# One step of a token scan: gate on ScalarE, a reordered delta-rule head, and centred columns in a PSUM bank of their own

**Profile.** The page is one execution under the profiler, slowest core; times in us unless marked ns, Lnnn a source line. Parts: engine busy times, 40 slices in busy tenths (PEclk is TensorE's granted clock), DMA queues, the critical chain, the costliest instruction groups (busy, mean ns, idle before and its releaser), DMA issues. The chain is left out here.

```text
span 5918.8 us, 93574 instructions
## 1 busy us (share of the span) xinstructions
PE 3429.7 (58%) x27262; PEld 2479.3 (42%) x27263; DVE 3324.3 (56%) x12593; ACT 1423.8 (24%) x5880; POOL 539.3 (9%) x629
## 2 busy tenths in 40 slices
PE   6772006996335656656565666656565768217860
PEld 4541004774223444444344444444444546205650
DVE  3335423553545878788687878868786444531111
ACT  2221002332222222222222222222222154102220
POOL 0000570001650000000000000000000000030012
PEclk8885558998665555555555555555555577558985
DMA  5102113223220010100101010010101100003431
GB/s 167 34 0 72 46 49 93 78 78 104 88 77 21 17 29 16 29 18 15 31 17 31 15 31 17 15 32 15 31 16 41 43 3 0 1 29 113 133 107 30
DMA packets 357823, 263.66 MB, mean 45 GB/s; under 512 B 92452, under 2 KB 310741, under 8 KB 355349
## 3 DMA queue, kind: packets, MB, share of 16 engines
q1 hardware_dynamic: 341031, 225.31, 13.5%
q0 software_dynamic: 16384, 33.59, 1.9%
HBM read 161.64 MB, written 97.62 MB: 44 GB/s over the span
## 5 line engine op out<-in xcount | busy, mean ns | idle before, releaser
L1444 PE MATMUL banks<-scan_prod_e,scan_same_b 128*128 128x64 f32 x1728 | 402.2, 425 | 104.7 <-DVE scan_prod_e L1663 104.1
L1444 PEld LDWEIGHTS banks<-scan_prod_e,scan_same_b 128*128 128x128 f32 x1728 | 378.1, 330 | 180.0 <-DVE scan_prod_e L1663 180.0
L1505 PE MATMUL banks<-ident,scan_aK 32*64 32x16 f32 x512 | 50.7, 272 | 418.7 <-DVE scan_aK L1663 418.7
L1469 PE MATMUL banks<-ident,scan_no 32*16 32x32 f32 x2048 | 77.5, 230 | 364.8 <-DVE scan_no L1794 363.2
L2053 POOL MEMSET mha_head<- 128x8 f32 x1 | 0.1, 105 | 2979.1 <-POOLq L80 2979.1
L1511 PEld LDWEIGHTS banks<-scan_w2K_T,scan_base_p 128*64 128x64 f32 x4096 | 229.1, 224 | 49.1 <-ACT scan_w2K_T L1617 36.9
L1511 PE MATMUL banks<-scan_w2K_T,scan_base_p 128*64 128x2 f32 x4096 | 240.0, 247 | 0.0
L1505 PEld LDWEIGHTS banks<-ident,scan_aK 32*64 32x64 f32 x512 | 37.2, 199 | 448.8 <-DVE scan_aK L1663 428.0
L1469 PEld LDWEIGHTS banks<-ident,scan_no 32*16 32x16 f32 x2048 | 43.1, 101 | 420.8 <-issue 417.0
L2525 DVE COPY experts_y<-banks 128x256 f32<-128x256 f32 x64 | 27.2, 425 | 327.3 <-PE banks L2483 327.3
L842 PE MATMUL banks<-w_up,experts_xT 128*128 x576 | 209.4, 445 | 0.3 <-DVE experts_xT L881 0.3
(11 more groups left out here) (629 smaller groups left out, 9459.8 us busy)
## 6 DMA issues: line engine op xcount, KB each, us to landing
scan_in_rep<-record SPq DMA_DIRECT2D x524, 64.2 KB, 1.9
experts_w<-in_L_ffn_w_dram SPq DMA_DIRECT2D x128, 256.0 KB, 2.9
experts_x<-dispatched SPq DMA_DIRECT2D x288, 64.0 KB, 1.8
results<-experts_y SPq DMA_DIRECT2D x288, 64.0 KB, 1.6
dispatched<-attn_zeros SPq DMA_DIRECT2D x1, 16384.0 KB, 59.9
record<-scan_in_rec SPq DMA_DIRECT2D x8, 1028.0 KB, 4.1
dispatched<-attn_zeros SPq DMA_DIRECT2D x1, 8192.0 KB, 88.1
scan_keep_all<-keep SPq DMA_DIRECT2D x8, 1024.0 KB, 5.2
```

Of the source, the lines that this page charges most:

```text
L1444: mm = pe.matmul(A_, same_b[:, :], prod_e[:, i, :], start=i == 0, stop=i == last - 1)
L1469: mm = pe.matmul(OT_[32 * j:32 * j + DH, :], no[B * j:B * j + B, :], core.ident[B * j:B * j + B, B * j:B * j + B], start=True, stop=True)
```

**Starting point.**

- median of 3 runs: 5935.27 us (5905.52 to 6092.53)
- profiled execution: 5920.5 us, span 5918.8 us
- TensorE (PE) busy: 3429.7 us, 58%
- VectorE (DVE) busy: 3324.3 us, 56%
- ScalarE (ACT) busy: 1423.8 us, 24%
- scan steps: first softmax 1831.8 us, last 4530.0 us (128 steps)
- granted TensorE clock, 3300 to 4000 us: 0.51
- DVE, PE, ACT busy in these 700 us: 550.55, 427.09, 188.14 us

**Computes.**

```python
B, N, SD, H, NH, DH = 32, 64, 128, 64, 4, 16
def step(carry, tok):
    slots, St = carry
    q = tok @ sb_wq + sb_bq
    a = softmax(einsum('bd,bnd->bn', q, slots) / scale, -1)
    read = einsum('bn,bnd->bd', a, slots)
    slot_out = read @ sb_wo + sb_bo
    wr = tok @ sb_ww + sb_bw
    g = sigmoid(a)[..., None]
    slots = (1 - g) * slots + g * (a[..., None] * wr[:, None, :])
    xh = tok @ p_win + p_bin
    ba = softmax((xh @ b_wq + b_bq) @ b_keys.T / scale, -1)
    xh = xh + einsum('bn,bnd->bd', ba, slots) @ bp_w + bp_b
    for l in range(2):
        qkv = xh @ dn_wqkv[l] + dn_bqkv[l]
        qh, kh, vh = heads of qkv
        kh = kh / (norm(kh) + 1e-06)
        beta = sigmoid(xh @ dn_wbeta[l] + dn_bbeta[l])
        Sk = einsum('bhij,bhj->bhi', St[l], kh)
        Sl = St[l] + (beta[..., None] * (vh - Sk))[..., None] * kh[:, :, None, :]
        o = einsum('bhij,bhj->bhi', Sl, qh)
        xh = _ln(xh + o @ dn_wo[l] + dn_bo[l], dn_lng[l], dn_lnb[l])
    g2 = sigmoid(ba)[..., None]
    slots = (1 - g2) * slots + g2 * (ba[..., None] * xh[:, None, :] @ sup_w + sup_b)
    return (slots, St), slot_out + xh @ op_w + op_b
```

**Change tried.** Head products: `dv` is formed as `rk*S k - v` straight from the sum, without `vb = beta*v`; `beta` moves into `rb`, which now scales `kn` and `rkq`. Gate: `omg = exp(-ln(1 + exp(a)))` in three ScalarE instructions, in place of one there and an add and a reciprocal on VectorE; the product `prod_a` moves into the place of those two. Bank: the centred columns `R1_` of layer one go from bank 2 to bank 7, as products of their own (64 columns), and the rest of bank 2 (113 columns) follows them. The products of `first` and `eighth` move from behind `xoT`'s product to ahead of `aK`'s, after `rstd2_ready`. Those into bank 7 from `first` and `xhT` stand behind the copy of the turned pair (`base_n_ready`).

```diff
--- before.py
+++ after.py
@@ -1209,7 +1209,7 @@
     Z = ScanShapes
     N, H, J, DH, CH, SD = Z.N, Z.H, Z.J, Z.DH, Z.CH, Z.SD
     LOADS = 11 + Z.L * (9 * J)
-    PER = 770
+    PER = 706
     QB = 3 * DH + 1
     NC = 2 + 2 * CH // J
     KEEP, DELTA = 0, 1
@@ -1274,7 +1274,6 @@
         qkv = sb("qkv", [P, 3 * DH + 1])
         gates, small, inverse = sb("gates", [P, 2]), sb("small", [P, 2]), sb("inverse", [P, 2])
         ssq, kq, rkq, rb = (sb(n, [P, 1]) for n in ("ssq", "kq", "rkq", "rb"))
-        vb = sb("vb", [P, DH])
         state = [sb(f"state{l}", [P, DH, DH]) for l in range(Z.L)]
         mprod, msum = sb("mprod", [P, 2, DH, DH]), sb("msum", [P, 2, DH])
         kn, dv = sb("kn", [P, DH]), sb("dv", [P, DH])
@@ -1287,8 +1286,8 @@
         names = ("w_loaded", "consts_ready", "w_ready", "pool_chain", "turned", "sup_T_ready", "sup_bp_in_psum", "sup_bp_ready", "base_in_psum", "base_first",
                  "rows_loaded", "coefs_stored", "coefs_loaded", "keep_stored", "keep_loaded", "pairs_loaded", "l0_stored", "l0_loaded", "row_stored", "u_stored", "reads_stored",
                  "outer_done", "base_ready", "q_chunk_ready", "l0_in_psum", "l0_copied", "base_p_in_psum", "base_p_ready",
-                 "part_ready", "early_ready", "nmax_ready", "exp_ready", "rden_ready", "E_ready", "aK_ready", "aK_in_psum", "a_T_ready",
-                 "w2K_ready", "w2K_in_psum", "w2K_T_ready", "kap_ready", "xhT_in_psum", "xhT_ready", "xs_ready", "xoT_in_psum", "xoT_ready", "qkv_in_psum", "e2_in_psum", "qkv_ready", "eb_ready", "ssq_ready",
+                 "part_ready", "early_ready", "nmax_ready", "exp_ready", "rden_ready", "omg_ready", "aK_ready", "aK_in_psum", "a_T_ready",
+                 "w2K_ready", "w2K_in_psum", "w2K_T_ready", "kap_ready", "xhT_in_psum", "xhT_ready", "xs_ready", "xoT_in_psum", "xoT_ready", "qkv_in_psum", "r1_in_psum", "e2_in_psum", "qkv_ready", "eb_ready", "ssq_ready",
                  "nrm_ready", "no_ready", "no_seen", "oT_in_psum", "oT_ready", "r2_in_psum", "var2_ready", "rstd1_ready", "rstd2_ready", "mult_ready", "v_read",
                  "pads_ready", "turned_w", "w_oT_ready", "right_ready", "mixed", "turn_ready", "mixed_x", "mixed_b", "doubled", "mixed_o", "from_ready",
                  "u_in_psum", "row_p_ready", "u_ready", "coefs_done", "snapped", "reads_done",
@@ -1299,7 +1298,7 @@
         bank = core.bank
         XT_, XO_, U_ = bank[6][:, 0:B], bank[0][0:H, 32:32 + B], bank[0]
         E_, A_, T_ = bank[1][:, 0:QB], bank[1][:, 64:64 + N], bank[7][:, 0:P]
-        E2_, R1_, V_ = bank[2][:, 0:QB], bank[2][:, QB:QB + H], bank[2][:, QB + H:QB + 2 * H]
+        E2_, R1_, V_ = bank[2][:, 0:QB], bank[7][:, 256:256 + H], bank[2][:, QB:QB + H]
         OT_, R2_ = bank[5][:, 0:B], bank[5][:, 64:64 + H]
         AK = bank[3][:, 256:512].rearrange("p (t b) -> p t b", t=CH)
         WK_ = bank[1][:, 128:128 + B]
@@ -1444,16 +1443,10 @@
                         mm = pe.matmul(A_, same_b[:, :], prod_e[:, i, :], start=i == 0, stop=i == last - 1)
                     mm.then_inc(S["early_ready"], 1)
 
-                def rows_of_xo(c, t, tau):
+                def rows_of_xo(t, tau):
                     j = tau % J
                     pe.wait_ge(S["xs_ready"], t + 1)
                     pe.matmul(XO_, xs[0:B, :], core.ident[0:B, 0:B], start=True, stop=True).then_inc(S["xoT_in_psum"], 1)
-                    if tau == 0:
-                        pe.wait_ge(S["base_p_ready"], c * 2 + 3)
-                    for h in range(2):
-                        pe.matmul(XT_[H * h:H * h + H, :], in_rep[tau % 4][:, Z.XH:Z.XH + H], eighth[:, :], start=True, stop=False)
-                    for b in range(J):
-                        pe.matmul(bank[2][B * b:B * b + B, 0:QB + 2 * H], first[:, :], from_b[:, b, :], start=True, stop=False)
                     pe.wait_ge(S["w2K_ready"], t + 1)
                     for h in range(2):
                         mm = pe.matmul(WK_[64 * h:64 * h + 64, :], w2K[0:B, :], alternate[:, h, :], start=True, stop=True)
@@ -1500,11 +1493,18 @@
                     pe.wait_ge(S["a_T_ready"], c + 1)
                     for tau in range(CH):
                         t = c * CH + tau
+                        if tau == 0:
+                            pe.wait_ge(S["base_p_ready"], c * 2 + 3)
+                        pe.wait_ge(S["rstd2_ready"], t + 1)
+                        for h in range(2):
+                            pe.matmul(XT_[H * h:H * h + H, :], in_rep[tau % 4][:, Z.XH:Z.XH + H], eighth[:, :], start=True, stop=False)
+                        for j in range(J):
+                            pe.matmul(bank[2][B * j:B * j + B, 0:QB + H], first[:, :], from_b[:, j, 0:QB + H], start=True, stop=False)
                         pe.wait_ge(S["aK_ready"], t + 1)
                         for h in range(2):
                             mm = pe.matmul(AK[64 * h:64 * h + 64, tau, :], aK[0:B, :], core.ident[0:B, h:B:2], start=True, stop=True)
                         mm.then_inc(S["aK_in_psum"], 1)
-                        rows_of_xo(c, t, tau)
+                        rows_of_xo(t, tau)
                         pe.wait_ge(S["w2K_T_ready"], t + 1)
                         for p in range(B // 2):
                             half = slice(H * (p % 2), H * (p % 2) + H)
@@ -1521,13 +1521,21 @@
                             mm = pe.matmul(bank[1][B * j:B * j + B, 0:QB], xhT[:, :], w_q0[:, j, :], start=True, stop=True)
                         mm.then_inc(S["qkv_in_psum"], 1)
                         for j in range(J):
-                            pe.matmul(bank[2][B * j:B * j + B, 0:QB + 2 * H], xhT[:, :], from_x[:, j, :], start=False, stop=False)
+                            pe.matmul(bank[2][B * j:B * j + B, 0:QB + H], xhT[:, :], from_x[:, j, 0:QB + H], start=False, stop=False)
                         read_pair(tau)
                         pe.wait_ge(S["base_n_ready"], t + 1)
                         pe.transpose(T_, base_T[:, 2 * tau:2 * tau + 2, :].rearrange("d b n -> d (b n)"), core.ident[:, :]).then_inc(S["turned_pair"], 1)
+                        pe.wait_ge(S["base_n_ready"], t + 2)
+                        for j in range(J):
+                            pe.matmul(bank[7][B * j:B * j + B, 256:256 + H], first[:, :], from_b[:, j, QB + H:], start=True, stop=False)
+                        for j in range(J):
+                            pe.matmul(bank[7][B * j:B * j + B, 256:256 + H], xhT[:, :], from_x[:, j, QB + H:], start=False, stop=False)
                         turn_out(t, 0)
                         for j in range(J):
-                            mm = pe.matmul(bank[2][B * j:B * j + B, 0:QB + 2 * H], oT[:, :], from_o[:, j, :], start=False, stop=True)
+                            mm = pe.matmul(bank[7][B * j:B * j + B, 256:256 + H], oT[:, :], from_o[:, j, QB + H:], start=False, stop=True)
+                        mm.then_inc(S["r1_in_psum"], 1)
+                        for j in range(J):
+                            mm = pe.matmul(bank[2][B * j:B * j + B, 0:QB + H], oT[:, :], from_o[:, j, 0:QB + H], start=False, stop=True)
                         mm.then_inc(S["e2_in_psum"], 1)
                         if tau < CH - 1:
                             early(t + 1, live(tau + 1))
@@ -1592,7 +1600,7 @@
                     act.copy(mult[:, 1:2], in_rep[tau % 4][:, Z.ZS:Z.ZS + 1]).then_inc(S["mult_ready"], 1)
 
                 with act.Fori(0, Z.CHUNKS) as c:
-                    step.enter(c, CH * 5)
+                    step.enter(c, CH * 7)
                     act.copy(q_chunk[:, :, 0:CH], qT_all[:, :, bass.ds(c * CH, CH)]).then_inc(S["q_chunk_ready"], 1)
                     take_a_T(c)
                     take_multipliers(c, 0)
@@ -1606,7 +1614,9 @@
                         act.wait_ge(S["nmax_ready"], t + 2)
                         act.activation(e_a[:, :], logits[:, :], ACT.Exp, bias=nmax[:, :], accum_out=den[:, :]).then_inc(S["exp_ready"], 1)
                         act.wait_ge(S["rden_ready"], t + 1)
-                        act.activation(E[:, :], e_a[:, :], ACT.Exp, scale=rden[:, :]).then_inc(S["E_ready"], 1)
+                        step(act.activation(E[:, :], e_a[:, :], ACT.Exp, scale=rden[:, :]))
+                        step(act.activation(E[:, :], E[:, :], ACT.Ln, bias=1.0))
+                        act.activation(omg[:, :], E[:, :], ACT.Exp, scale=-1.0).then_inc(S["omg_ready"], 1)
                         slot, j = late((tau - 1) % CH)
                         jq = slice(B * j, B * j + B)
                         before, jb = own((tau - 1) % CH)
@@ -1645,7 +1655,7 @@
                             act.wait_ge(S["oT_in_psum"], t * 2 + l + 1)
                             act.copy(oT[:, :], OT_).then_inc(S["oT_ready"], 1)
                             if l == 0:
-                                act.wait_ge(S["e2_in_psum"], t + 1)
+                                act.wait_ge(S["r1_in_psum"], t + 1)
```

(21 more changed lines are left out.)

**Outcome.** The kernel now needs 2.9% less time.

| | kernel before | kernel after |
|---|---|---|
| median | 5925.31 us (5905.52 to 6092.53, 4 runs) | 5748.91 us (5743.58 to 5756.79, 4 runs) |
| ratio after to before, 95% interval | | 0.9714 [0.968, 0.9748] |
| profiled execution | 5920.5 us | 5743.6 us |
| scan, first to last softmax (`rden` to `rden`, 127 steps) | 2698.2 us | 2533.7 us |
| span ahead of the scan, and behind it | 1832.2 and 1388.4 us | 1833.2 and 1374.9 us |

What follows compares the result with a forecast made beforehand. Bound by 128 serial steps of about 21 us, a DVE, ACT and PE relay with no engine full; 0.69 + 0.15 + 0.30 = 1.14 us a step, 146 us off 5935 us, gives about 5787 us, range 5745 to 5828.

Steps and rivals of the forecast that it cites:

- The main cause: Gate to layer zero: w2K's product, finished input at 3304.60, starts near 3304.66 instead of 3305.36; xhT and first qkv follow 0.7 us earlier.
- The gate: Stretch to layer zero's first qkv: three ACT operations end about when DVE's reciprocal did; gain 0.69 us a step.
- VectorE's room: Ahead of the first qkv: no DVE idle time with ten live groups; prod_a, 0.75 us, moved into the gate's wait, compensates.
- The heads: Chain of operations without vb: 0.15 us a layer; layer zero's counts in all steps, layer one's is lost with ten live groups.
- Layer one's variance: Wait for 177-column products, 0.82 us, becomes 0.44 us with 64 columns, so rstd1 comes 0.38 us earlier.
- What was given back: Behind layer one, `early` holds PE: layer one's 0.53 us counts in 9 steps of 16, 0.30 us on average.

**Why the prediction was right, and which of its terms were off.**

**The main cause.** In each step the product of w2K stood on TensorE behind products that had nothing to wait for (177 columns from `first`), and it started 0.76 us after w2K was finished. The change puts them into TensorE's idle time ahead of aK's product, and w2K's product then starts 0.05 us after w2K. Put back in their old place, with everything else as in the changed kernel, they cost 82 us (5830.9 against 5748.9 us) with VectorE's work unchanged (3197.5 against 3199.0 us); moved alone in the kernel before, they win 66 us (5854.9 against 5920.9 us). The prediction had the product start about 0.70 us sooner by this move. On this step the prediction was right. The page "TensorE: Matmul & The Clock Gate" of the Trainium skill, section "The mechanism", says that matmuls start and end in program order and that only weight loads are pulled ahead; the trace agrees: w2K's product never passed the products before it; in all 128 steps of the kernel before it started 0.43 us after the last of them had started.

**The gate was worth more than forecast.** The prediction took the three ScalarE instructions to end about when VectorE's reciprocal did, and so gave the stretch from softmax to layer zero 0.69 us a step. That term was too small; it measured 0.96 us (122.6 us in 128 steps). The exponential takes 0.35 us as before, but the logarithm and the second exponential only 0.26 us each, against an add of 0.17 us and a reciprocal of 0.55 us with VectorE's steps between them. w2K starts 1.15 us after the softmax's reciprocal and no longer 1.42 us. While w2K's product stands behind the other products this 0.27 us is worth nothing: in the changed kernel with these put back, w2K stood ready 0.83 us before its product, where it was 0.76 us in the kernel before, and the stretch was only 0.21 us shorter than in the kernel before, about what the products of `first` are shorter (0.60 us with 113 columns, 0.82 us with 177). With them moved, it counts: with the gate put back on VectorE (and prod_a in its old place) the kernel took 5809.9 us, with prod_a alone in its old place 5777.0 us, 33 us less. The page "VectorE: DVE Perf Modes" of the Trainium skill, section "First, the fixed hardware budget", says that reciprocal is an iterative divide; the rows agree as far as they go, 0.55 us for 64 elements against 0.17 us for the add.

**VectorE's room, as forecast.** The prediction said that with ten live groups VectorE has no idle time ahead of the first qkv, and that prod_a in the gate's wait would make up for it. With prod_a alone put back the kernel took 5777.0 us, 28 us more, all of it late in the chunks (26.8 us between `xhT` and the first qkv). In the gate's wait prod_a holds w2K up a little itself at ten live groups, 0.13 us a step (3.7 us in all), which the prediction left out.

**The heads.** 0.15 us a layer was forecast; each layer's stretch is 0.14 us shorter (16.5 and 18.1 us in 128 steps). With the heads put back alone the kernel took 5763.3 us, 14 us more.

**Layer one's variance.** The prediction took 0.38 us, from 0.82 us for 177 columns against 0.44 us for 64. The products in a bank of their own do give 0.38 us, but the stretch came out 0.31 us shorter (36.8 us): VectorE now waits for two semaphores ahead of layer one's qkv, and starts it 0.30 us after ScalarE starts `rstd1`, where it was 0.23 us. With the bank put back the kernel took 5771.9 us, and this 0.07 us stayed; with the heads put back it stayed too. At tau 5 the distance is 0.30 us in all six kernels that have the second wait, and 0.23 us in the two that don't (the kernel before, and the same with the products of `first` moved). That points to the second wait, which was not taken out by itself.

**What was given back.** `early`, two passes of TensorE for each live group, stands between the layers. With ten groups it holds TensorE for 1.46 us after layer one's output is ready (0.82 us before the change). The prediction counted layer one's gains in 9 of 16 steps, 0.30 us a step net; the traces give 36.8 + 18.1 - 18.4 us in 128 steps, 0.29 us. That the two agree so closely is in part luck. Where the gain counts in full it is 0.45 us and not 0.53 us; at tau 8 to 10, where the prediction counted nothing, 0.27 to 0.37 us are left: TensorE turned to layer one's output 0.15 us after it before the change and turns to it 0.38 to 0.49 us after it now, but only 0.07 to 0.18 us of that reach `rstd2`. At tau 11 to 13 all of the gain is lost.

**The sum.** Forecast 0.69 + 0.15 + 0.30 = 1.14 us a step, 146 us, and 5787 us. (From 5935.3 us that is 5789 us; the recorded 5787 us is 2 us off its own sum.) Measured, in 128 steps: 122.6 + 16.5 + 36.5 = 175.6 us, 1.37 us a step, less 9.7 us at other places (7.1 us of them at the chunk's turn); of the 165.9 us left, 164.5 us lie between the first and the last softmax. The time, 5748.9 us, is near the low end of the range given (5745 to 5828 us). Of the 38 us that it came out faster, 18.5 us lie in the scan, where the gate's 0.27 us (34 us in all) outweighs the smaller terms; the rest is that the forecast started from 5935.3 us where four runs have a median of 5925.3 us (10 us), and the spread of the stretch behind the scan. That less VectorE work as such explains the gain does not hold: it fell by 125 us, but putting back the products of `first`, the bank, or the place of prod_a each cost 23 to 82 us with that work unchanged (within 7 us busy).

**What to carry to other kernels.**

In an engine's list, put instructions whose inputs are long there ahead of the wait that its engine idles in, not behind it. Price two engines' versions of a small function by their durations in the trace (here 0.26 us for a logarithm on ScalarE, 0.55 us for a reciprocal on VectorE), and ask what else stands between its end and its reader: the faster gate gave nothing while the product that reads it stood behind others. Where work grows through a loop, work out a gain at both ends of it; at tau 11 to 14 the bank of its own was worth nothing here, and at tau 0 to 7 0.38 us.

**What was not expected.**

- Single steps carry a delay of 0.1 to 0.35 us at a fixed place, in all chunks alike, and it moves when the program changes. In the kernel after, at tau 6, VectorE starts layer one's qkv 2.73 us after `no`, and at tau 5 it is 2.37 us, with ScalarE's `rstd1` at 2.07 us in both. With the heads put back, which adds two VectorE instructions a step, tau 6 is without it, and so it is with the gate put back, which adds two as well; the three kernels with as many VectorE instructions as the kernel after have it. What it waits for does not show, and stays open; it is worth 1 to 3 us of the kernel for each place.
- 3072 more matmuls, in products of 64 and 113 columns instead of 177, cost no time that shows: at tau 11 to 14, where the bank wins nothing, a step is as long with them as without (within 0.01 us), and the bank by itself made the kernel 23 us faster.
